# Row transposes and compression of the next batch moved from the tail of a turn into attention units 24 to 29

**Profile.** How to read it: one execution, slowest core, us unless ns; L and a number is a source line. 1 busy time by engine, 2 the same in 40 slices (tenths; PEclk the granted TensorE clock), 3 DMA queues, 4 the chain that set the end, 5 groups by cost and what they waited for, 6 DMA issues and landing times. The chain is left out here.

```text
span 1302.6 us, 16067 instructions
## 1 busy us (share of the span) xinstructions
PE 1017.5 (78%) x5405; PEld 569.1 (44%) x5426; DVE 1003.5 (77%) x1006; ACT 710.6 (55%) x1435; POOL 472.6 (36%) x187
## 2 busy tenths in 40 slices
PE   5468797986888799588878968888932378999997
PEld 3235454533455453345555434555412133444443
DVE  2599899667989966799996579999896799534434
ACT  3467677447767743766775466777203134444342
POOL 0025555202555530255553016546563245101010
PEclk9679998997999999799999978999965589999999
DMA  9026676501866660087657008666700600202020
GB/s 309 4 56 139 130 148 133 124 2 42 202 142 134 133 143 3 24 194 151 147 124 168 20 24 190 137 144 144 203 0 32 238 1 1 97 1 97 0 97 32
DMA packets 44584, 133.76 MB, mean 103 GB/s; under 512 B 7440, under 2 KB 8208, under 8 KB 35296
## 3 DMA queue, kind: packets, MB, share of 16 engines
q0 software_dynamic: 9216, 67.11, 26.6%
q1 hardware_dynamic: 25952, 48.80, 11.0%
q10 hardware_dynamic: 9344, 16.91, 4.2%
HBM read 52.98 MB, written 8.52 MB: 47 GB/s over the span
## 5 line engine op out<-in xcount | busy, mean ns | idle before, releaser
L1331 POOL TENSOR_TENSOR ring<-ring,c_sb 128x2048 f32<-128x2048 f32 x44 | 199.4, 4532 | 242.7 <-DVE ring L1111 242.7
L568 PE MATMUL SC<-k_sb,queries 128*128 128x512 f32 (+3 forms) x512 | 188.6, 478 | 68.5 <-ACT probs L833 43.0
L1111 DVE TENSOR_TENSOR_SCAN ring<-dA,ring 128x2048 f32<-128x2048 f32 x44 | 198.1, 4502 | 2.6 <-ACT dA L845 2.6
L845 ACT ACTIVATE dA<-dt,A 128x511 f32<-128x511 f32 x256 | 170.2, 721 | 7.3 <-DVE dA L1192 7.3
L833 ACT ACTIVATE probs<-SC,nmax 128x128 f32<-128x128 f32 (+3 forms) x256 | 132.7, 529 | 58.3 <-DVE nmax L1079 57.8
L568 PEld LDWEIGHTS SC<-k_sb,queries 128*128 128x128 f32 x512 | 82.8, 202 | 130.1 <-ACT probs L833 73.3
L809 ACT ACTIVATE probsT<-TR 128x512 f32<-128x512 f32 (+1 forms) x192 | 95.9, 527 | 68.6 <-PE TR L583 68.2
L1535 DVE SCALAR_TENSOR_TENSOR hlo<-hid,hscale,hhi 128x512 f16<-128x512 f32 x64 | 66.9, 1052 | 85.5 <-ACT hhi L1594 85.5
L703 PE MATMUL SC<-wo_sb,heads_out 128*128 128x512 f32 x256 | 116.1, 607 | 7.2 <-DVE xs L1043 7.2
L1079 DVE TENSOR_REDUCE nmax<-SC 128x2 f32<-128x256 f32 (+3 forms) x128 | 103.7, 813 | 17.7 <-PE SC L570 17.4
L583 PE MATMUL TR<-ident,probs 128*128 128x128 f32 x640 | 99.9, 283 | 18.9 <-ACT rT_shift L809 18.7
(11 more groups left out here) (194 smaller groups left out, 1848.1 us busy)
## 6 DMA issues: line engine op xcount, KB each, us to landing
y<-ring POOLq DMA_DIRECT2D x44, 1024.0 KB, 7.8
y<-padded POOLq DMA_DIRECT2D x20, 1024.0 KB, 7.9
c_sb<-c_scratch ACTq DMA_DIRECT2D x64, 256.0 KB, 4.3
xn<-in_x SPq DMA_DIRECT2D x5, 1024.0 KB, 8.4
zn<-x_scratch SPq DMA_DIRECT2D x5, 1024.0 KB, 6.6
xs<-in_x SPq DMA_DIRECT2D x4, 1024.0 KB, 13.9
queries<-rot SPq DMA_DIRECT2D x64, 64.0 KB, 2.3
x_scratch<-xs SPq DMA_DIRECT2D x4, 1024.0 KB, 5.4
```

Source lines behind the costliest of these rows:

```text
L568: mm(o[:, e, 0:keys], q_sb[:, g % 2, 2 * a + e, qt * P:(qt + 1) * P], k_sb[:, g, 0:keys], start=True, stop=False)
L845: last = nc.scalar.activation(dA[s % 2][:, m, 1:S], dt[:, m, 1:S], ACT.Exp, scale=A[:, m, s:s + 1])
L1111: V.tensor_tensor_scan(r, dA[s % 2][:, :, :].rearrange("p m l -> p (m l)"), r, 0.0, ALU.mult, ALU.add)\
L1331: G.tensor_tensor(by_rows(ring[s % 3]), by_rows(ring[s % 3]), c_sb[:, s % 2, :].unsqueeze(1).broadcast_to([P, NI, S]), ALU.mult).then_inc( ...
```

**Starting point.**

- profiled execution: 1304.36 us, span 1302.6 us
- TensorE matmul busy: 1017.5 us (78%)
- VectorE busy: 1003.5 us (77%)
- ScalarE busy: 710.6 us (55%)
- GpSimd busy: 472.6 us (36%)
- second turn, units 22 to 31 (405 to 456 us): TensorE 39.7, VectorE 50.9, ScalarE 39.8 us busy
- its tail and the next front (472 to 545 us): TensorE 60.8, VectorE 46.8, ScalarE 37.3 us busy
- prologue (0 to 60 us): TensorE 34.1, VectorE 22.2, ScalarE 21.5 us busy

**Reference program.**

```python
x = x + attn(layernorm(x), ...)
x = x + mamba(ctx, z=layernorm(x), ...)
x = x + ffn(layernorm(x), ...)
# attn: cq  = norm(x @ w_dq) * gamma_q;   q = cq @ w_uq        (16 heads of 96 + 32 rotated)
#       ckr = x @ w_dkv;  ckv = norm(ckr[:128]) * gamma_kv;    k_rope = rope(ckr[128:])
#       causal softmax(q k / sqrt(128)) v, 4 key/value groups; @ w_o
# mamba: c = silu(conv4(ctx @ in_proj.T));  dt, B, C = x_proj(c);  dt = softplus(dt_proj(dt))
#        state = state * exp(dt * A) + dt * c * B;  y = sum over 16 states of state * C
#        (y + D * c) * silu(z)
```

**Change tried.** The transposes of the next batch's rows are done in units 24 and 26 (two column blocks each) and the compression in units 27 and 29. The row statistics they need move from unit 24 to unit 16. The compressed rows are written over the rows in `xn` instead of over `probs`; the load of the next rows therefore waits until the front has read them. VectorE's norm of the compressed rows moves ahead of the convolution (34 instead of 38), ScalarE's part of it from 38 to 36. The lists of who uses which slot of SC and bank of TR are extended by the moved uses, and stay the same in the last turn, which has no next batch. The prologue keeps one list, with the moved steps after the context projection.

```diff
-NORM_AT = UNITS - 8
+NORM_AT = UNITS - 16
+XT_AT, IN_AT = (UNITS - 8, UNITS - 6), (UNITS - 5, UNITS - 3)
+PROLOGUE = (UNITS, UNITS + 1) + XT_AT + IN_AT + tuple(range(UNITS + 2, LAST + 1))
...
-            comp = probs[...][:, 0:NT * (2 * CQ + KR)]...
+            comp = xn[:, :, 0:2 * CQ + KR]
...
+                if n in IN_AT:
+                    sc_uses.append(("in", IN_AT.index(n), (in_evac, IN_AT.index(n) + 1, 1)))
             sc_uses += [("inp", 0, (inp_evac, 1, 1)), ("inp", 1, (inp_evac, 2, 1)),
-                        ("in", 0, (in_evac, 1, 1)), ("in", 1, (in_evac, 2, 1)), ("wo", 0, (x1_ready, 1, 0)),
+                        ("wo", 0, (x1_ready, 1, 0)),
...
+            def earlier(i, uses, half, at):
+                k = at - 1
+                while half(k) != half(at) or k >= 0 and isinstance(i, int) and i == B - 1 and uses[k][2][2] == 1:
+                    k -= 1
+                return k
...
             def sc_free(eng, i, kind, n):
-                free(eng, i, sc_uses, sc_place[kind, n] - 2)
+                free(eng, i, sc_uses, earlier(i, sc_uses, lambda k: k % 2, sc_place[kind, n]))
...
 (loads of the next rows)
-                    sp.wait_ge(*xt_done(b, ND))
+                    sp.wait_ge(*krot_ready(b, 1))
+                    sp.sem_inc(issued, 1)
+                    sp.wait_ge(*ct_done(b, 2))
                     sp.sem_inc(issued, 1)
                     sp.dma_start(xn[:, :, :], x_t[after]).then_inc(xn_loaded.sem, 16)
...
 (TensorE)
-                    if n == UNITS + 2:
-                        stream_transposed(i, b)
-                    if n in (UNITS + 3, UNITS + 4):
-                        compress(i, b, n - UNITS - 3)
+                    if n in XT_AT:
+                        stream_transposed(i, b, XT_AT.index(n))
+                    if n in IN_AT:
+                        ...
+                        compress(i, b, IN_AT.index(n))
...
 (ScalarE)
-                    if n == UNITS + 2:
-                        for c in range(ND):
+                    if n in XT_AT:
+                        for c in (2 * XT_AT.index(n), 2 * XT_AT.index(n) + 1):
                             act.wait_ge(*xt_done(b, c + 1))
                             copy(xnT[:, c, :], tr_bank("xt", c)).then_inc(xt_evac.sem, 1)
...
-                    if n in (UNITS + 3, UNITS + 4):
-                        k = n - UNITS - 3
+                    if n in IN_AT:
+                        k = IN_AT.index(n)
...
-                    if n == UNITS + 6:
+                    if n == UNITS + 4:
                         act.wait_ge(*cn_rstd(b, 2))
...
 (VectorE)
+                    if n == UNITS + 2:
+                        compressed_norm(i, b)
                     if n == UNITS + 3:
                         convolution(i, b)
                     if n == UNITS + 5:
                         silu(i, b)
-                    if n == UNITS + 6:
-                        compressed_norm(i, b)
...
-                for n in range(UNITS, LAST + 1):
+                for n in PROLOGUE:
                     next_batch(-1, n, 0)
```

More of the change, by code:

```diff
@@ L254, in decoder_kernel @@
             probs = sb("probs", [P, 2, 2, S])
-            comp = probs[:, :, :, :].rearrange("p k e s -> p (k e s)")[:, 0:NT * (2 * CQ + KR)].rearrange("p (t c) -> p t c", t=NT)
+            comp = xn[:, :, 0:2 * CQ + KR]
             kt1, kt2, kt3, kt4 = (rot1[:, k * P:(k + 1) * P].rearrange("p (t m) -> p t m", t=NT) for k in range(4))
@@ L443, in decoder_kernel @@
                         tr_uses.append(("pt", m, (pt_evac, m + 1, 0)))
-            tr_uses += [("xt", c, (xt_evac, c + 1, 1)) for c in range(ND)]
+                if n + 2 in XT_AT:
+                    h = XT_AT.index(n + 2)
+                    tr_uses += [("xt", c, (xt_evac, c + 1, 1)) for c in (2 * h, 2 * h + 1)]
             tr_place = {(kind, n): at for at, (kind, n, _) in enumerate(tr_uses)}
@@ L451, in tr_free @@
                 at = tr_place[kind, n]
-                free(eng, i, tr_uses, at - 2 if at >= 2 else max(k for k in range(len(tr_uses)) if k % 2 == at) - len(tr_uses))
+                free(eng, i, tr_uses, earlier(i, tr_uses, lambda k: k % len(tr_uses) % 2, at))
             block = outer.enter_context(nc.Block())
@@ L642, in context_proj, with stream_transposed @@
                     last.then_inc(inp_done.sem, 1)
[L644 to L648, removed]
-                    for c in range(ND):
+                def stream_transposed(i, b, h):
+                    if h == 0:
+                        pe.wait_ge(*xn_ready(b, 1))
+                        if not in_turn(i):
+                            pe.wait_ge(w_loaded[0], NW[0])
+                    elif not in_turn(i):
+                        pe.wait_ge(*xt_evac(b, 2))
+                    for c in (2 * h, 2 * h + 1):
                         tr_free(pe, i, "xt", c)
@@ L670, in x_proj @@
                     pe.wait_ge(*u_ready(b, 1))
+                    if not in_turn(i):
+                        pe.wait_ge(*in_evac(b, 2))
                     sc_free(pe, i, "xp", 0)
@@ L710, in next_batch @@
                         context_proj(i, b, n - UNITS)
-                    if n == UNITS + 2:
-                        stream_transposed(i, b)
-                    if n in (UNITS + 3, UNITS + 4):
-                        compress(i, b, n - UNITS - 3)
+                    if n in XT_AT:
+                        stream_transposed(i, b, XT_AT.index(n))
+                    if n in IN_AT:
+                        if not in_turn(i):
+                            pe.wait_ge(w_loaded[1], NW[1])
+                            pe.wait_ge(*(in_evac(b, 1) if IN_AT.index(n) else inp_evac(b, 2)))
+                        compress(i, b, IN_AT.index(n))
                     if n == UNITS + 8:
@@ L786, in turn @@
                             half_tile(i, HALVES.index(n), last_turn)
-                for n in range(UNITS, LAST + 1):
-                    if n == UNITS + 3:
-                        pe.wait_ge(w_loaded[1], NW[1])
+                for n in PROLOGUE:
                     next_batch(-1, n, 0)
```

**After the run.** The kernel now needs 1.9% more time.

The change makes the kernel slower: 1330.27 us, the median of four runs (1327.82 to 1330.86), against 1304.99 us before. The ratio is 1.019, with a 95% interval of 1.0176 to 1.0205. The time lies outside the forecast range, on the forecast side.

The account below looks back on a forecast made before the run. VectorE was taken to bound the units, and a chain from convolution taps to softplus the tail. Terms -19 + 12 + 10 = +3 us, perhaps 1 more for clock, gave 1308 us, range 1298 to 1317.

Parts of the forecast that it names:

- a lower clock: In the tail, behind TensorE's new wait: perhaps 1 us more for the whole kernel.
- the units pay: In units 28 and 30, compression makes VectorE idle 3.1 us a turn, the last turn too: +12 us.
- The slots: Each inserted compression takes a score slot; the next score waits for the preceding unit's exponentials: 3.1 us a turn.
- The tails: After the last attention output, the gate ends 2.9 us and the x projection starts 6.3 us earlier: -19 us over three.
- The prologue: Before the first turn, with nothing to hide the moved steps, convolution starts at about 39 instead of 28.46: +10 us.

**Why the prediction was wrong.**

It forecast 1308 us, 3 us more than before: 19 us gained in the three tails, 12 us lost to slots in the units, 10 us lost in the prologue. The kernel took 1330.27 us, 25 us more. The direction held; the size did not: one cost was missed, and the cost of a lower clock was put far too low.

**The main cause.** Two added costs make up nearly all of the loss. In the prologue, compression and norm stand ahead of the convolution with nothing beside them: with the old order put back there alone, the kernel took 1317.61 us, 12.7 us less. In the turns, ScalarE's normalisation of the next rows, moved from unit 28 to unit 20, makes VectorE wait: with a quarter of it left, the kernel took 1318.41 us, 11.9 us less. The rest nearly balances: the three tails, from the last attention output to the next batch's product, became 12.0 us shorter, lower clock included, and the waits that compression and transposes bring to the units, with the last turn's 3.3 us, took about as much back.

**The missed step: "the units pay" for the slots alone.** The forecast had no term for the row statistics and the normalisation, which moved as well: they were put at nothing, without a reason. The 2.92 us of ScalarE in the third group of units (16 to 23) held up the exponentials; TensorE's next score waited 3.67 us for them and then ran at a granted clock of 0.54 (436.6 to 438.4 us), and VectorE waited 3.57 us in the second turn (3.86 and 4.70 in the first and third). At unit 28 of the kernel before, ScalarE had waited 2.80 us for VectorE shortly ahead of the same work, and VectorE did not wait for it. ScalarE's timeline of the kernel before:

```profile
440.33 0.47 ACT L833 ACTIVATE probs<-SC,nmax 128x256 f32<-128x256 f32 x1 [2.80 <-DVE nmax L1079]
...
444.51 2.92 ACT L881 ACTIVATE xn<-xn,rT_shift,rstd 128x512 f32<-128x512 f32 x4
```

Moving the normalisation two units later, to unit 22, changed nothing (1329.93 us): there it is equally exposed. Which part of the third group leaves ScalarE so little room was not isolated further.

**The slots: near in size, but partly by luck.** PSUM's score tile has two slots, used by turns. The forecast said that each compression takes one, that the next score then waits for the exponentials of the unit just before, and took over two waits that the second group of units (8 to 15) already had at the same positions, 3.1 us a turn; the matmuls themselves were mostly to fill idle time. Measured were 3.81 us in the second turn and, in the last turn with no compression at all, 4.35 us. But at unit 28 of the three turns with compression the slot was not what came last. TensorE's and ScalarE's timelines of the kernel after, second turn:

```profile
458.66 4.56 PE L682 MATMUL SC<-w_in_sb,queries 128*128 128x320 f32 x16
463.06 0.81 PE L583 MATMUL SC<-k_sb,queries 128*128 128x384 f32 x2
```

```profile
460.88 0.20 ACT L854 ACTIVATION_READ_ACCUMULATOR probs<-SC,nmax 128x1 f32 x1
```

The exponentials of unit 27 were done at 461.08. The score of unit 28 began 2.0 us later, right behind the 4.56 us of compression and without a wait (2.1 and 2.0 us later in the first and third turns). At unit 30 exponentials and compression ended together, within 0.3 us. In the last turn the score of unit 28 did wait for the exponentials:

```profile
922.79 1.65 PE L583 MATMUL SC<-k_sb,queries 128*128 128x384 f32 x2 [3.68 <-ACT probs L854]
```

Behind this wait the granted clock was 0.56 (921 to 925 us), and the matmuls of the score's two heads took 1.65 and 1.59 us instead of 0.81 and 0.86. So at unit 28 the slot and a lower clock made VectorE's wait there (2.20 us), and the matmuls made most of it in the other turns (2.49 us in the second); that the two are alike in size is luck. With compression moved to units 28 and 30, where VectorE scans for 4.4 to 5.0 us before the next row maximum instead of feeding for 2.3, the three turns and the last stretch gained 11.0 us, 2.9 of them in the tails. The first transposes add 1.08 us of waits in the second turn, for which the forecast had no term; no run isolates them.

**The tails: the start right, the clock mis-sized.** The x projection came 6.5 us earlier after the last attention output (15.7 instead of 22.2 us), against 6.3 forecast. The forecast gave 1 us in all to a lower clock. Measured: TensorE, which now stands idle for 5.2 us ahead of the x projection, came back at a granted clock of 0.50, 1.2 GHz, and the x projection took 6.26 us instead of 3.60 (5.69 and 6.32 in the first and third tails). The windows of the second tail after the change (columns: stretch, length, busy time of each engine, granted clock, DMA share, GB/s):

```profile
core 0: us, PE busy (x) PEld busy (x) DVE busy (x) ACT busy (x) POOL busy (x), PEclk, DMA share, GB/s
500.00:505.00 5.00, 4.86 (x12) 1.88 (x10) 4.93 (x9) 0.73 (x2) 0.00 (x0) 1.00 0.16 31
505.00:510.00 5.00, 0.00 (x0) 0.00 (x0) 3.02 (x3) 1.91 (x1) 0.00 (x0) 0.84 0.00 0
510.00:513.00 3.00, 2.96 (x4) 1.33 (x5) 0.00 (x0) 0.00 (x0) 0.00 (x0) 0.50 0.00 0
513.00:516.00 3.00, 3.00 (x5) 1.04 (x5) 0.00 (x0) 0.00 (x0) 0.00 (x0) 0.62 0.00 0
516.00:520.00 4.00, 4.00 (x10) 1.62 (x9) 2.98 (x6) 1.18 (x2) 0.00 (x0) 1.00 0.04 8
```

With six unused matmuls in the gap the x projection took 3.69 us and the kernel 1323.29 us, 7.0 us less. The Trainium skill, TensorE: Matmul & The Clock Gate, section Part 1: The HAM clock gate, says that the clock is either 1.2 or 2.4 GHz and falls after idling; this trace agrees, with 0.50 behind the idle stretch and 1.00 before it and again from 516 us on.

**The prologue: right in kind, a fifth short.** The forecast of 10 us came from when the convolution could start, about 39 us. It started at 40.25, 11.8 us late, since the second compression, now a separate step, ended 1.0 us later and the norm, which waits for it, held the convolution until 40.3. A further 1.1 us came up to the product that ends the prologue, where the first dt projection took 3.69 us instead of 1.95 while other waits became shorter.

**What to carry to other kernels.**

Ask which engine has slack in the stage that work is moved to, for every piece that moves, the small preparations too: here 2.9 us on ScalarE in the wrong group cost 3.6 to 4.7 us a turn on the engine that sets the pace. A step that hides under other work in the loop lies bare in a prologue that shares its order, so the prologue wants an order of its own. And work taken out ahead of a waiting TensorE opens a gap that can be paid for in clock: check what the first matmuls after the new gap will cost at half rate.

**What the hardware showed that was not expected.**

A small VectorE addition (128x8) in the second tail took 3.07 us, where the same operation took 0.17 us before. VectorE's and GpSimd's timelines after the change:

```profile
490.95 3.07 DVE L71 TENSOR_TENSOR mtmp<-st 128x8 f32<-128x8 f32 x1
```

```profile
489.47 4.53 POOL L1352 TENSOR_TENSOR ring<-ring,c_sb 128x2048 f32<-128x2048 f32 x1 [2.72 <-DVE ring L1132]
```

It ended at 494.02, with GpSimd's product at 494.00. The kernel before had the same in another place: the addition of the row statistics in unit 24 (128x4) took 1.85 us and ended at 430.81, with GpSimd's product at 430.78. The Trainium skill, SBUF — State Buffer, section SBUF: two separate sides, says that a VectorE operation with two inputs in SBUF and a GpSimd operation that reads SBUF exclude each other for the whole instruction at the port pair that they share; this trace agrees, though here the delay lay almost wholly ahead of the last attention output and cost the tail little.
